# A Mamba-2 block with a ternary feed-forward layer: decay exponentials kept in PSUM, the relu's square read from the PSUM bank

## What was changed

ScalarE writes the exponentials back into the PSUM bank that it reads, and `weigh` reads them there; `Lb` is no longer used for them, and ScalarE's wait for the previous `weigh` is dropped. `relu_square` becomes one operation that takes max(bank, 0) times `r`, with one operand in PSUM; the constant `u_relu` is squared once, so that `r` carries the whole scale. The banks are now in use until VectorE has read them: TensorE's waits on `l_done` and `r_done` become waits on `m_done` and `r2_done`.

```diff
             def decay_matrix(s, c, g):
                 act.wait_ge(d_mm, at(s, 2 * NC, 2 * c + g))
-                if c:
-                    act.wait_ge(m_done, at(s, 2 * NC, 2 * c + g - 2))
-                nc.scalar.activation(Lb[:, g], d_banks[g][:, :], ACT.Exp).then_inc(l_done, 1)
+                nc.scalar.activation(d_banks[g][:, :], d_banks[g][:, :], ACT.Exp).then_inc(l_done, 1)
...
# vector engine, preparation of the feed-forward weights, once
                     step(V.tensor_scalar(u_relu[:, :], p2[:, 3:4], 1.0 / 8192 / XS, mx[:, 5, 1:2], ALU.mult, ALU.mult))
+                    step(V.tensor_scalar(u_relu[:, :], u_relu[:, :], u_relu[:, :], None, ALU.mult))
...
# weigh
-                V.tensor_tensor(Mb[:, 2 * (c % 2) + g], Lb[:, g].rearrange("p (h t) -> p h t", h=4),
+                V.tensor_tensor(Mb[:, 2 * (c % 2) + g], d_banks[g][:, :].rearrange("p (h t) -> p h t", h=4),
                                 Gm[:, c].unsqueeze(1).to_broadcast([P, 4, P]), ALU.mult).then_inc(m_done, 1)
...
-            def relu_square(s, j):
+            def relu_square(s, j, last=False):
                 dve.wait_ge(r_done, at(s, NJ, j))
                 if j >= 2:
                     dve.wait_ge(rl_done, at(s, NLP, j - 2))
-                V.tensor_tensor(r2[:, j % 2], r[:, j % 2], r[:, j % 2], ALU.mult).then_inc(r2_done, 1)
+                bank = down_banks[j % 2] if last else up_banks[j]
+                V.scalar_tensor_tensor(r2[:, j % 2], bank[:, :], 0.0, r[:, j % 2], ALU.max, ALU.mult).then_inc(r2_done, 1)
...
# tensor engine: project(s, 0), decay_logs, up, down
-                        pe.wait_ge(l_done, at(s - 1, 2 * NC, 2 * NC - 1))
+                        pe.wait_ge(m_done, at(s - 1, 2 * NC, 2 * NC - 1))
...
-                    pe.wait_ge(l_done, at(s, 2 * NC, 2 * c + g - 2))
+                    pe.wait_ge(m_done, at(s, 2 * NC, 2 * c + g - 2))
...
                 elif last:
                     if j >= 2:
-                        pe.wait_ge(r_done, at(s, NJ, j - 2))
+                        pe.wait_ge(r2_done, at(s, NJ, j - 2))
                 elif j != 3:
-                    pe.wait_ge(r_done, at(s, NJ, j - 1 if j < 3 else j - 2))
+                    pe.wait_ge(r2_done, at(s, NJ, j - 1 if j < 3 else j - 2))
...
                 if c == 0:
-                    pe.wait_ge(r_done, at(s, NJ, NJ - 1))
+                    pe.wait_ge(r2_done, at(s, NJ, NJ - 1))
```

More of the change, by code:

```diff
@@ L66 @@
 DVE_PICK, DVE_MX_IN, DVE_MXD_IN, DVE_P2_IN, DVE_IN, DVE_LOW_IN, DVE_WO32 = 1, 3, 5, 7, 11, 17, 24
-DVE_MX_WO, DVE_MXD_WO, DVE_WO, DVE_SUMS, DVE_DN, DVE_WEFF, DVE_MX_UP, DVE_MXD_UP, DVE_LOW_UP, DVE_ALL = 25, 27, 41, 34, 43, 67, 69, 71, 79, 84
+DVE_MX_WO, DVE_MXD_WO, DVE_WO, DVE_SUMS, DVE_DN, DVE_WEFF, DVE_MX_UP, DVE_MXD_UP, DVE_LOW_UP, DVE_ALL = 25, 27, 41, 34, 43, 67, 69, 71, 79, 85
 def build(nc, u, in_proj_w, conv_w, conv_b, dt_bias, A_log, D, norm_w, out_proj_w,
@@ L153, in build @@
         Xdt, XD, Xst = tok[:, 0:2], tok[:, 2:4], tok[:, 4:6]
-        Lb = sb("Lb", [P, 2, 512])
+        raw_out = sb("raw_out", [P, 2, 512])
         Mb = sb("Mb", [P, 4, 4, P])
@@ L183, in build @@
         raw_in = tok[:, :, :].rearrange("p a b -> p (a b)")[:, 0:(NT + 1) * DM].rearrange("p (j n) -> p j n", n=DM)
-        raw_out = Lb
         wo32 = Mb[:, 0:2, :, :].rearrange("p a b c -> p (a b c)").rearrange("p (m n) -> p m n", m=DI // P)
@@ L1176, in finish @@
                 for j in range(NJ):
-                    relu_square(s, j)
+                    relu_square(s, j, last=True)
                 for j in range(NLP, NJ):
```

## The program it belongs to

```python
x = x + mixer(layernorm(x))          # mixer: in_proj, causal conv, silu, then
#   h_t = h_(t-1) * exp(dt_t * A) + x_t * dt_t * B_t ;  y_t = C_t . h_t   (8 heads)
#   y = y + D * x ; y = norm_w * y * rsqrt(mean(y * y) + eps) * silu(z) ; y @ out_proj_w.T
h = bitlinear(layernorm(x), w_fc) + gate * (layernorm(x) @ v.T @ fast_b.T @ u.T)
r = maximum(h, 0.0)                  # hidden width 1024
x = x + bitlinear(r * r, w_proj)
```

## The kernel as it stood

| what | value |
|---|---|
| time, median of three runs | 1253.69 us (1252.99 to 1255.13) |
| span of the profiled execution | 1249.7 us |
| TensorE matmul busy | 1067.6 us, 85% |
| VectorE busy | 1032.5 us, 83% |
| ScalarE busy | 716.1 us, 57% |
| GpSimd busy | 679.4 us, 54% |
| mean granted TensorE clock | 0.966 |

### Its profile

The page is one execution under the profiler, slowest core; times in us unless marked ns, Lnnn a source line. Parts: engine busy times, 40 slices in busy tenths (PEclk is TensorE's granted clock), DMA queues, the critical chain, the costliest instruction groups (busy, mean ns, idle before and its releaser), DMA issues.

```text
span 1249.7 us, 23106 instructions
## 1 busy us (share of the span) xinstructions
PE 1067.6 (85%) x7541; PEld 697.5 (56%) x7541; DVE 1032.5 (83%) x1988; ACT 716.1 (57%) x1265; POOL 679.4 (54%) x894
## 2 busy tenths in 40 slices
PE   4677989889998889898898898998898888989877
PEld 3355565555656556564655556564565646556553
DVE  7788788878889789887888788887888978889753
ACT  3753657547474655746565474756657465755633
POOL 6552374745547374653747456473755546474563
PEclk9897999999999999999999999999999999999998
DMA  5000000000000001000000000000010000000000
GB/s 164 1 2 1 18 5 31 1 25 13 10 26 6 32 1 35 1 10 27 5 31 1 19 18 10 26 6 31 1 35 1 9 28 5 31 1 18 1 18 18
DMA packets 24696, 22.40 MB, mean 18 GB/s; under 512 B 5352, under 2 KB 24064, under 8 KB 24576
## 3 DMA queue, kind: packets, MB, share of 16 engines
q1 hardware_dynamic: 24576, 20.84, 5.2%
HBM read 12.45 MB, written 8.39 MB: 17 GB/s over the span
## 4 chain that ended last, share of the span: by engine, by line
issue 31%; POOL 24%; DVE 21%; ACT 12%; PE 10%; DVEq 1%; POOLq 1%; DMA 1%; ACTq 0%; SPq 0%
POOL rT L425 5%; DVE acc L973 3%; POOL ti L397 2%; DVE r L1048 2%; ACT xc L581 2%; POOL x2l L421 2%; POOL tok L384 2%; POOL hd L390 2%; POOL rv L403 2%; PE ps_t L1328 2%; PE ps_f L1489 2%; POOL rv L415 2%; POOL ygl L409 1%; POOL xl L378 1%; DVE xn L891 1%
## 5 line engine op out<-in xcount | busy, mean ns | idle before, releaser
L425 POOL TENSOR_TENSOR rT<-r,rT 128x512 f16<-128x512 f32 x96 | 130.7, 1363 | 171.5 <-ACT rT L636 171.4
L1048 DVE TENSOR_TENSOR r<-r 128x512 f32<-128x512 f32 x128 | 123.1, 964 | 72.1 <-ACT r L632 67.0
L983 DVE TENSOR_TENSOR Mb<-Lb,Gm 128x512 f32<-128x512 f32 x128 | 133.9, 1056 | 23.3 <-ACT Lb L605 23.3
L1427 PEld LDWEIGHTS ps_y<-tok,Mb 128*128 128x128 f32 x1024 | 125.1, 194 | 36.1 <-DVE Mb L983 23.1
L1427 PE MATMUL ps_y<-tok,Mb 128*128 128x64 f32 x1024 | 124.9, 276 | 15.2 <-DVE Mb L983 15.2
L636 ACT ACTIVATE rT<-r 128x512 f16<-128x512 f32 x128 | 80.8, 631 | 86.0 <-DVE r L1048 85.9
L409 POOL TENSOR_TENSOR ygl<-yg,ygh 128x512 f16<-128x512 f32 x64 | 80.5, 1258 | 87.3 <-ACT ygh L617 87.3
L1328 PE MATMUL ps_f<-xn2T,w_up 128*128 128x512 f16 x474 | 116.8, 383 | 3.0 <-ACT r L632 1.8
L1328 PE MATMUL ps_t<-w_o,ygT 128*128 128x256 f16 x768 | 97.8, 279 | 23.2 <-DVE tok L997 17.5
L621 ACT ACTIVATE x2h<-xn 128x256 f16<-128x256 f32 x64 | 26.6, 415 | 135.0 <-DVE xn L1041 135.0
L1328 PEld LDWEIGHTS ps_t<-w_o,ygT 128*128 128x128 f16 x768 | 74.3, 102 | 45.6 <-DVE tok L997 25.4
(11 more groups left out here) (274 smaller groups left out, 2832.6 us busy)
## 6 DMA issues: line engine op xcount, KB each, us to landing
x_sb<-in_L_attn_u SPq DMA_DIRECT2D x16, 512.0 KB, 3.5
out<-ob SPq DMA_DIRECT2D x64, 128.0 KB, 1.7
tok<-in_L_attn_in_proj_w SPq DMA_DIRECT2D x1, 1280.0 KB
rT<-in_L_ffn_w_fc SPq DMA_DIRECT2D x1, 1024.0 KB, 8.1
rT<-in_L_ffn_w_proj SPq DMA_DIRECT2D x1, 1024.0 KB, 10.6
Lb<-in_L_attn_out_proj_w SPq DMA_DIRECT2D x1, 512.0 KB, 5.7
raw_u<-in_L_ffn_u SPq DMA_DIRECT2D x1, 64.0 KB, 10.4
tok<-in_L_attn_in_proj_w SPq DMA_DIRECT2D x1, 8.0 KB
```

The source lines that it names most:

```text
L425: nc.gpsimd.tensor_tensor(rT[:, LO, j], r2[:, j % 2], rT[:, HI, j], ALU.subtract).then_inc(rl_done, 1)
L983: V.tensor_tensor(Mb[:, 2 * (c % 2) + g], Lb[:, g].rearrange("p (h t) -> p h t", h=4), Gm[:, c].unsqueeze(1).to_broadcast([P, 4, P]), ALU. ...
L1048: V.tensor_tensor(r2[:, j % 2], r[:, j % 2], r[:, j % 2], ALU.mult).then_inc(r2_done, 1)
L1427: i = mm(ps_y[:, h * HD:(h + 1) * HD], Mb[:, 2 * (c % 2) + h // 4, h % 4, :], Xdt[:, c % 2, h * HD:(h + 1) * HD], start=True, stop=True)
```

## Measured

The edit saved 4.2% of the run time.

The kernel after the change takes 1199.95 us (1199.66 to 1201.52, four runs) against 1253.34 us before on the same chip: a ratio of 0.9577, 95% interval 0.9563 to 0.959. The forecast had the direction and less than a third of the size: 17 us forecast, 53 us measured, outside the range that ended at 1214.

The account below looks back on a forecast made before the run. TensorE (63.26 us busy) and VectorE (62.42) of 71 were taken to bound each round together; 3.1 us credited less 1.9 charged gave 1.2 a round, 18 us over 15 rounds: 1236 us, range 1214 to 1262.

Parts of the forecast that it names:

- Contention with GpSimd that a PSUM operand avoids: VectorE's weighings and squares: long ones with two SBUF operands coincide with GpSimd work; one PSUM operand avoids this.
- VectorE gains 4.4 us a round: Weighings and squares on VectorE, at 738 ns or less, save together 70 us, or 4.4 us a round.
- The bound of 738 ns: Upper limit for the new weighing and square, from the convolution's same-size operation with one operand in PSUM.
- TensorE loses 2 us a round: Up products of tiles 1 and 2, sharing a bank, wait for the square: 1.2 and 0.8 us stall; 1.9 charged.
- nothing elsewhere: Other banks are read well before they are wanted, so the longer hold costs nothing there.
- About 70% of VectorE's gain is credited: TensorE and VectorE share the bound, so 3.1 of VectorE's 4.4 us a round is credited.
- The sum: Per round 3.1 us credited less 1.9 charged: 1.2 us net, over 15 full rounds 18 us, giving 1236 us.
- The way to the other side: Both new TensorE stalls reach the round's end, VectorE's time becomes idle: 1284 us at worst; slower given 0.16.
- Both halves were priced alike, by mean durations: Means of 1056 ns (weighing) and 964 ns (square) against 738: 128 weighings save at least 41 us, 128 squares 29.

## Review

### Why the prediction was right in its parts and wrong in its sum

The main cause of the 53 us: in each round several of the sixteen weighings and squares (seven in the round compared), each with both operands in SBUF, had to stand still behind GpSimd operations, and with one operand in PSUM they do not. VectorE's busy time on them fell from 257.0 to 175.2 us, and the round compared from 70.9 to 67.5 us (the mean of 13 rounds from 72.75 to 69.51). Two experiments show it. With three of GpSimd's operations cut to a few columns the weighing fell from 1056 to 737 ns with its operands untouched; and in that quiet kernel the change was worth nothing (1177.6 us with it, 1173.45 without). The cost beside it is the longer hold of the banks, 1.46 us in the round compared: TensorE may write a bank again only when VectorE, and not ScalarE, has read it. The seven stretched by over 0.4 us were four weighings and the squares of tiles 1, 5 and 7.

Point by point:

- *Contention with GpSimd that a PSUM operand avoids.* Right, and shown. Its form is a full stop, not a slowdown: all 104 operations of over 0.8 us ended 0.55 us after a GpSimd operation that had started first.
- *VectorE gains 4.4 us a round.* A little low. The bound of 738 ns came from the convolution's operation, which also reads a scalar for each partition from SBUF; the new operations take 683 to 687 ns. The two groups lost 82 us instead of the 70 forecast. When five of the squares were written with such a scalar, they took 745 to 747 ns.
- *TensorE loses 2 us a round at the bank that tiles 0 to 2 share, 1.2 at tile 1 and 0.8 at tile 2, and nothing elsewhere.* Right in place, high in size. Tile 1's product stalls 1.34 us instead of 0.15, which is the 1.2; tile 2's stalls 0.18 us and not 0.8. VectorE runs 1.46 us late behind both. "Nothing elsewhere" held only because the squares became short as well: with the new waits alone and the operands left in SBUF, TensorE idled 16.5 us before the products into a bank that alternates, against 0.8 before the change. That kernel took 1277.6 us, 25 us or 1.7 a round more; that this lies near the 1.9 charged is luck, since a part of it comes from banks that were priced at nothing.
- *About 70% of VectorE's gain is credited, as the two engines share the bound.* This is the step that failed. It turned the round's busy shares, 63.26 and 62.42 of 71 us, into a discount, with no row behind it. Instruction by instruction, what is gained at one stretched operation stays gained to the end of the round: -3.12 us at the weighing of chunk 3, -3.39 at the next round's start. Of the 5.56 us that the seven stretched operations lost, 4.85 reached the end of the round, 87%. TensorE's 63 busy us were no floor near enough: the round went to 67.5 with TensorE busy 62.56. And the stretched operations stood where VectorE was the tighter of the two: from 660 to 680 us in the trace of before it was busy 18.12 of 20 us, TensorE 15.91.
- *The sum.* The forecast was 1.2 us a round, 3.1 credited less 1.9 charged. Full credit, 4.4 - 1.9 = 2.5, adds 1.3 us a round and is the largest of three corrections; the operations at 683 ns add 0.8 and the stall at 1.46 adds 0.4. That is 3.7 us a round, against 3.4 in the round compared and 3.24 in the mean of 13 rounds, which make 42.1 us of the 49.9 between the two spans.
- *The way to the other side: the stalls pass in full while VectorE's time becomes idle.* The first half held and the second did not. Where the stalls are bought for little, little is gained: with only the relu's square read from PSUM the kernel took 1247.96 us, a ratio of 0.9967 (0.9934 to 0.9999).
- *Both halves were priced alike, by mean durations.* That hid where the gain lies. With only the decay exponentials kept in PSUM the kernel took 1203.4 us against 1199.95 with both, so the relu's half adds what cannot be told from nothing. Its squares of tiles 5 and 7 had been stretched by 0.95 and 0.84 us, and its stall took 1.46. With the decays and only the squares of tiles 3 to 7 read from PSUM, the stall fell away and the kernel took 1183.0 us.

### What to carry to other kernels

Where VectorE's operations of one shape differ in length by a factor of two, set their ends against GpSimd's: a fixed distance means that they stand behind one another. Here moving one operand to PSUM removed that stretch, and in the kernel with a quiet GpSimd it gained nothing else. Price the stretched instructions one by one, not by the group's mean, and credit them in full where other engines wait for VectorE; a discount needs a row. A PSUM operand holds its bank longer. In this kernel that was free on banks that alternate, as long as the operation that reads them was short, and where the next product needs the same bank it cost about what the squares' half gained.

### What was unexpected of the hardware

- The exclusion has one clean signature here: stretched operations end 0.55 us after GpSimd's, whatever their own length (up to 1.73 us, and 2.23 once). In the traces of the five experiments that still have operations of over 0.8 us, all 261 of them do so too, at 0.544 to 0.553 us. GpSimd's operations gain too when VectorE stops asking: its low part of the square went from 1363 to 1170 ns in the mean.
- ScalarE's exponential written in place in PSUM costs what the one written to SBUF did: 582 and 566 ns in the mean for the two banks, against 586 and 594.
- The same 128x512 f32 operation with one PSUM operand takes 683 ns with a constant as its scalar and 745 ns with a scalar read per partition (the first of its two arithmetic steps also differs, a maximum in one and a product in the other, and the two were not tried apart).
- A caution on reading: the profile puts 37.3 us of the squares' idle time down to GpSimd's `rT`. In the round shown, the square of tile 2 starts at 564.12; ScalarE's relu, for which it waits, ends at 563.99, and GpSimd's operation that ends at 564.00 belongs to tile 1, for which it does not wait. The cause there is the relu, late through the bank's hold.
